# Edge and threshold tests as bytes in the four planes of a word, all made by VectorE, with one fp32 transpose for four column tiles

## Chip, core and metric

The kernel runs on one core of one Trainium2 chip. The metric is the device time of one execution in microseconds (us). The engines are TensorE (PE in the profile; PEld is its weight load), VectorE (DVE), ScalarE (ACT), GpSimd (POOL) and SyncE (SP), which issues most DMAs.

## What is computed

N is 4096 rows of x with F = 128 features, adj is a 4096 x 4096 matrix of zeros and ones, mostly zeros but for its first rows and columns. Two layers follow one another, each on a layer norm of its input and each added to it. The first is graph attention with two uses of the attention matrix U:

```python
feat_1 = x @ a[:F]; feat_2 = x @ a[F:]
e = leaky_relu(feat_1 + feat_2.T, 0.2)
U = softmax(where(adj > 0, e, -9e15), axis=1)
prop_u = U @ x                       # first pass over U
rowsum = sum(U * 0.5 * U, axis=1)
... # feat from x, prop_u, rowsum; soft threshold
pu = U @ feat                        # second pass over U
... # out from feat, pu, rowsum, h0
```

The second layer is a mixture of 8 experts (128 to 256 to 128, exact gelu), of which each row takes the two with the largest logits.

## The kernel before

exp(leaky_relu(f1 + f2)) is a product of a factor of the row and a factor of the column, one pair of factors where f1 + f2 is positive and another where it is negative. So U @ x becomes two sums with 0/1 masks: over the edges with -f1 < f2 (g = 0, positive) and over the others (g = 1, negative). A mask carries the power of two of the column's factor; the rest of the factor is multiplied into v, which holds x for each g as an fp16 high and low part (256 columns). `sq` holds the squares of the factors for the row sums.

A superblock `s` is four row tiles (SB = 4, W = 512 rows); there are S = 8, and T = 32 column tiles. The **first phase** takes one superblock after the other:

- SyncE brings adj in chunks of four row tiles by four column tiles (1 MB, two buffers). `next_chunks` issues a chunk when the edge test of the chunk two before has been made.
- The edge test adj > 0 is made in bf16: ScalarE takes three of the four row tiles (`edge_signs`, L451), VectorE the fourth (L602).
- TensorE transposes them, 128 x 128 at a time, eight for a pair of column tiles (`turn`, L998).
- VectorE makes a code of 0, 1 or 2 for each pair (`codes`, L670): the threshold test thr < f2 plus the transposed edge from PSUM, written as one byte to `edges`, which keeps all codes in SBUF.
- From the code ScalarE makes the positive mask (`positive_masks`, L459, Relu with a scale and a bias) and VectorE the negative one (`negative_masks`, L681, is_equal and mult). They go to `ring`, which has four places of one column tile each.
- TensorE multiplies: for each column tile, row tile and g one matmul of 256 columns (`sums`, L1014) and one of six columns for the squares (L1018), on the same mask as weights.

At the end of a superblock ScalarE evacuates and scales (`evacuate`, L470), VectorE reads the squares (`read_squares`, L698) and combines (`combine`, L690), and GpSimd finishes the rows of that superblock beside the next one (`finish_rows`, L342 to L400). In the first superblock v is made as well: ScalarE the high parts (L482), VectorE three low parts for each pair of tiles (`low_parts`, L659), GpSimd the fourth quarter (L334 to L337). VectorE copies the thresholds of a superblock once (L733).

The **second phase** (`propagate`) reads the codes again, makes masks and multiplies by feat (L1014 alone, two column tiles in each of 16 turns `p`), with the rows' second layer norm, the router and the experts (L1099, L522, L1111, L900) of the superblocks before woven in by hand, each at a fixed `p`. Its first round makes v anew from feat.

Every engine has its own queue in the order written; semaphores tie them together, as `ring_free`, on which the mask makers wait for TensorE:

```python
            def negative_masks(s, jt, pair, p, coded=False):
                for q in range(2):
                    dve.wait_ge(ring_free, pair * 2 + (q + 1))
                    if not coded:
                        dve.wait_ge(code_done, pair * 2 + (q + 1))
                    nc.vector.tensor_scalar(ring[:, 1, (2 * p + q) % 4, :],
                                                  edges[:, ds((jt + q) * N + s * W, W)], 2.0,
                                                  kpow[:, 2, ds(jt + q, 1)], ALU.is_equal, ALU.mult
                                            ).then_inc(neg_ready, 1)
```

Of the kernel before, what the change touches and what calls it, by code (L numbers as in the profile page):

```python
# [26 lines left out]
P = 128  # L27
# [14 lines left out]
HEADROOM = 60.0  # L42
VS = 512.0
QS = 2.0 ** -60
# [11 lines left out]
def program(nc, x, adj, h0, a, temp, gamma, beta, Wr, br, W1, b1, W2, b2, out):  # L56
    with ExitStack() as ctx:
# [3 lines left out]
        def sem(name):  # L61
# [15 lines left out]
        ring = sb("ring", [P, 2, 4, W], BF16)  # L77
# [7 lines left out]
        kpow = sb("kpow", [P, 3, T])  # L85
# [25 lines left out]
        natb = nat[:].bitcast(BF16).rearrange("p (c t w) -> p c t w", c=2, t=SB)  # L111
# [3 lines left out]
        hT = [nat[:, 0:1024].rearrange("p (k w) -> p k w", k=HH),  # L115
              sb("hT1", [P, HH, W])]
        w1s = [part.rearrange("p k (e h) -> p (k e) h", h=H) for part in hT]
        z = sb("z", [P, 2, W], F16)
        bound = sb("bound", [P, 8])
        x2 = sb("x2", [P, SB, F])  # L120
# [37 lines left out]
        gt_done, gt2_done, tp_done, code_done = sem("gt_done"), sem("gt2_done"), sem("tp_done"), sem("code_done")  # L158
        pos_ready, neg_ready, ring_free = sem("pos_ready"), sem("neg_ready"), sem("ring_free")
# [23 lines left out]
        BP = JB // 2  # L183
# [16 lines left out]
        def _(sp):  # L200
# [58 lines left out]
            sp.wait_ge(gt_done, 2 * B * S)  # L259
            sp.wait_ge(gt2_done, 2 * B * S)  # L260
            sp.wait_ge(code_done, 2 * S * PAIRS)
# [12 lines left out]
            with sp.Fori(0, S, 1) as s:  # L274
                sp.wait_ge(out_ready, s + 1)
                sp.dma_start(out_v[:, ds(s * SB, SB), :], x2[:]).then_inc(out_done, 16)
                sp.wait_ge(out_done, s * 16 + 16)
                sp.sem_inc(x2_free, 1)
# [7 lines left out]
        def _(pool):  # L286
# [26 lines left out]
            nc.gpsimd.tensor_scalar(pf[:, 19:21], pf[:, 13:15], QS, None, ALU.mult)  # L313
# [14 lines left out]
            nc.gpsimd.tensor_copy(wts[:, :, 2], pf[:, 11])  # L328
            nc.gpsimd.tensor_tensor(wts[:, :, 1], pf[:, 10], pf[:, 10], ALU.mult)
            nc.gpsimd.tensor_tensor(wts[:, :, 3], pf[:, 11], pf[:, 11], ALU.mult)  # L330
# [25 lines left out]
            def row_scales(s):  # L356
# [5 lines left out]
                nc.gpsimd.tensor_scalar(loc[:, 11], loc[:, 10], 0.5 / QS, None, ALU.mult)  # L362
# [69 lines left out]
        def _(act):  # L432
# [15 lines left out]
            def edge_signs(c, landed):  # L448

                act.wait_ge(adj_in[c], landed)  # L450
                nc.scalar.activation(natb[:, c, 0:SB - 1], adjc[:, c, 0:SB - 1], ACT.Sign).then_inc(gt_done, 1)  # L451

            def positive_masks(s, jt, pair, p, coded=False):

                for q in range(2):
                    if not coded:
                        act.wait_ge(code_done, pair * 2 + (q + 1))
                    act.wait_ge(ring_free, pair * 2 + (q + 1))
                    nc.scalar.activation(ring[:, 0, (2 * p + q) % 4, :],  # L459
                                               edges[:, ds((jt + q) * N + s * W, W)], ACT.Relu,  # L460
                                               bias=kpow[:, 1, ds(jt + q, 1)], scale=kpow[:, 0, ds(jt + q, 1)]
                                         ).then_inc(pos_ready, 1)

            def evacuate(s, pairs, weights):
# [3 lines left out]
                act.wait_ge(ring_free, pairs * 2 + RING)  # L468
# [17 lines left out]
            def step(s, b, prev=None, first=False, last=False):  # L486
                n = s * B + b
                edge_signs(1, n * 16 + 16)
                for p in range(BP):
                    if p == BP // 2 and not last:  # L490
                        edge_signs(0, n * 16 + 32)
# [687 lines left out]
```

## Time and profile before

| what | value |
|---|---|
| median of 3 runs | 924.08 us (923.08 to 1179.57) |
| span of the profiled execution | 924.2 us |
| mean granted TensorE clock | 0.971 |
| busy share | PE 90%, PEld 77%, DVE 79%, ACT 72%, POOL 21% |
| first phase / second phase | up to about 430 us / from there on |
| adj read | 64 issues of 1024 KB, 5.5 us to landing |

The span is from the first to the last instruction of one profiled execution and agrees with the median. A row of a timeline gives the start in us, the length in us, engine, line of the kernel and operation, output and inputs, shape, and how many like instructions in a row were merged into it. In brackets stands the time that the engine was idle ahead of it, and who ended that. The instructions of an engine overlap at their ends, so a distance from start to start is the cost of one, and its length is more. Matmuls overlap in the same way.

### The profile page before, as it was taken

To read this page: it belongs to the slowest core of one execution; us is meant where nothing else is said; L and a number is where in the kernel's file an instruction comes from. 1 tells how busy PE (TensorE), PEld (TensorE's weight loads), DVE (VectorE), ACT (ScalarE), POOL (GpSimd) and SP (SyncE) were. 2 spreads that over 40 slices of the span, in tenths; PEclk is the share of its full clock that TensorE was granted. 3 is DMA by queue.
4 is the path that set the end of the run, shared out by engine and by line. 5 is a ranking of instruction groups with operands and counts; after the bars stand their busy time and mean duration, and the time that the engine had idled before them with its cause. 6 is when DMAs were issued, how large, how long until landed. Compare 5 with 4: busy or idle time off the path is not lost.

```text
span 924.2 us, 27523 instructions
## 1 busy us (share of the span) xinstructions
PE 835.7 (90%) x8931; PEld 715.0 (77%) x8931; DVE 731.0 (79%) x1942; ACT 664.6 (72%) x921; POOL 197.9 (21%) x339
## 2 busy tenths in 40 slices
PE   1658899999999999998698999999999999999978
PEld 1647788888888888887576788888888888788846
DVE  7579999999999999998989676685867758577653
ACT  3378878787878787877677668677676877768543
POOL 2086151515151515151610101001010010101000
PEclk9679999999999999999999999999999999999979
DMA  6144566666666666654020101001010010100000
GB/s 183 60 148 139 186 203 199 203 198 201 201 197 203 194 204 193 195 160 127 24 75 6 36 2 46 1 11 34 11 34 0 11 34 11 34 0 24 22 12 12
DMA packets 58214, 88.60 MB, mean 96 GB/s; under 512 B 2712, under 2 KB 21696, under 8 KB 58176
## 3 DMA queue, kind: packets, MB, share of 16 engines
q1 hardware_dynamic: 56048, 81.82, 28.2%
q0 software_dynamic: 2128, 6.31, 2.3%
q8 instruction: 19, 0.31, 0.1%
q14 instruction: 19, 0.16, 0.1%
HBM read 83.91 MB, written 4.21 MB: 95 GB/s over the span
## 4 chain that ended last, share of the span: by engine, by line
PE 73%; DVE 14%; issue 4%; DVEq 3%; ACT 3%; DMA 1%; POOLq 1%; POOL 1%; SPq 0%; ACTq 0%
PE bank L1014 43%; PE bank L1111 12%; PE bank L1099 7%; PE bank L998 5%; DVE ring L681 3%; DVE v L659 2%; DVE edges L670 2%; DVE identb L880 1%; PE bank L987 1%; PE bank L1018 1%; PE bank L1081 1%; ACT ring L459 1%; DMA edges<-in_x 1%; PE bank L980 1%; DVEq L658 1%
## 5 line engine op out<-in xcount | busy, mean ns | idle before, releaser
L1014 PE MATMUL bank<-v,ring 128*128 128x256 f16 (+1 forms) x4096 | 550.2, 273 | 40.3 <-DVE ring L681 20.3
L459 ACT ACTIVATE ring<-edges,kpow 128x512 bf16 (+1 forms) x512 | 399.4, 809 | 114.4 <-PE bank L1018 39.2
L1014 PEld LDWEIGHTS bank<-v,ring 128*128 128x128 bf16 x4096 | 396.2, 98 | 107.9 <-issue 43.2
L1018 PE MATMUL bank<-sq,ring 128*128 (+1 forms) x2048 | 284.6, 167 | 0.0
L681 DVE TENSOR_SCALAR ring<-edges,kpow 128x512 bf16 (+1 forms) x512 | 249.4, 533 | 15.1 <-PE bank L1014 8.2
L670 DVE SCALAR_TENSOR_TENSOR edges<-thr,f,bank 128x512 f32 (+1 forms) x256 | 177.8, 740 | 22.9 <-PE bank L998 22.4
L1018 PEld LDWEIGHTS bank<-sq,ring 128*128 128x128 bf16 x2048 | 192.2, 96 | 3.6
L900 DVE SCALAR_TENSOR_TENSOR x<-bank,identb,x 128x128 f32<-128x128 f32 x256 | 72.0, 344 | 75.2 <-PE bank L1111 74.7
L1099 PE MATMUL bank<-z,stage 128*128 128x512 f16 x384 | 95.4, 385 | 0.9 <-DVE z L798 0.4
L451 ACT ACTIVATE nat<-stage 128x1536 bf16<-128x1536 f32 x64 | 94.1, 1470 | 0.9 <-DVEq L645 0.9
L998 PE MATMUL bank<-identb,nat 128*128 128x128 bf16 x1024 | 78.7, 220 | 13.5 <-POOLq L325 13.5
L419 POOL DMA_DIRECT2D xs<-in_x x8 | 6.4, 797 | 369.9 <-DVEq L891 304.2
L522 ACT ACTIVATE nat<-bank,bcol,bound 128x512 f32<-128x512 f32 x64 | 46.3, 773 | 40.4 <-PE bank L1099 40.3
L522 ACT ACTIVATE hT<-bank,bcol,bound 128x512 f32<-128x512 f32 x64 | 46.6, 779 | 39.6 <-PE bank L1099 39.6
L998 PEld LDWEIGHTS bank<-identb,nat 128*128 128x128 bf16 x1024 | 59.6, 98 | 15.5 <-issue 13.8
L1111 PEld LDWEIGHTS bank<-stage,nat 128*128 128x128 f32 x512 | 62.8, 193 | 4.8 <-issue 0.3
L1111 PEld LDWEIGHTS bank<-stage,hT 128*128 128x128 f32 x512 | 61.6, 192 | 5.3 <-ACT hT L522 1.8
L1111 PE MATMUL bank<-stage,hT 128*128 128x128 f32 x512 | 62.4, 275 | 1.6 <-ACT hT L522 1.6
L1099 PEld LDWEIGHTS bank<-z,stage 128*128 128x128 f16 x384 | 37.7, 99 | 33.7 <-issue 2.1
L1111 PE MATMUL bank<-stage,nat 128*128 128x128 f32 x512 | 62.8, 276 | 0.0
L342 POOL TENSOR_TENSOR loc<-loc,wts 128x16 f32<-128x16 f32 x8 | 3.4, 419 | 197.3 <-DVEq L692 197.3
L602 DVE TENSOR_SCALAR nat<-stage 128x512 bf16<-128x512 f32 x64 | 27.7, 433 | 3.0 <-issue 2.6
(184 smaller groups left out, 644.7 us busy)
## 6 DMA issues: line engine op xcount, KB each, us to landing
stage<-in_adj SPq DMA_DIRECT2D x64, 1024.0 KB, 5.5
edges<-in_x SPq DMA_DIRECT2D x4, 512.0 KB, 6.0
thr<-thr_dram SPq DMA_DIRECT2D x8, 256.0 KB, 5.5
xs<-in_x SPq DMA_DIRECT2D x8, 256.0 KB, 5.6
feat_dram<-xs SPq DMA_DIRECT2D x8, 256.0 KB, 4.7
xs<-in_x POOLq DMA_DIRECT2D x8, 256.0 KB, 3.3
nat<-in_L_gnn_h POOLq DMA_DIRECT2D x8, 256.0 KB, 4.0
nat<-feat_dram POOLq DMA_DIRECT2D x8, 256.0 KB, 3.8
```

Source lines behind the costliest of these rows:

```text
L451: nc.scalar.activation(natb[:, c, 0:SB - 1], adjc[:, c, 0:SB - 1], ACT.Sign).then_inc(gt_done, 1)
L459: nc.scalar.activation(ring[:, 0, (2 * p + q) % 4, :], edges[:, ds((jt + q) * N + s * W, W)], ACT.Relu, bias=kpow[:, 1, ds(jt + q, 1)], sc ...
L522: nc.scalar.activation(hT[e % 2][:, k, :], hb[k][:], ACT.Gelu, bias=bcol[:, e, k:k + 1], scale=bound[:, 6:7]).then_inc(h_ready, 1)
L602: nc.vector.tensor_scalar(natb[:, c, SB - 1], adjc[:, c, SB - 1], 0.0, None, ALU.is_gt).then_inc(gt2_done, 1)
L670: nc.vector.scalar_tensor_tensor(edges[:, ds(jt * N + s * W, W)], thr[:, 1, :], f2[:, ds(jt, 1)], tp[p % 2][:].bitcast(F16)[:, (q % 2) * W ...
L681: nc.vector.tensor_scalar(ring[:, 1, (2 * p + q) % 4, :], edges[:, ds((jt + q) * N + s * W, W)], 2.0, kpow[:, 2, ds(jt + q, 1)], ALU.is_eq ...
L900: ins = nc.vector.scalar_tensor_tensor(x2[:, t, :], yb[(e + 1) % 2][:, t * F:(t + 1) * F], wf[:, 0, t, e:e + 1], x2[:, t, :], ALU.mult, AL ...
L998: tr = nc.tensor.transpose(tp[p % 2][:].bitcast(BF16)[:, q * W + t * P:q * W + (t + 1) * P], natb[:, (p * 2) // CH % 2, t, k * P:(k + 1) * ...
L1014: mm = nc.tensor.matmul(acc[t][:, g * 2 * F:(g + 1) * 2 * F], lhs, v[:, g, ds(jt + q, 1), :], start=lead and g == 0, stop=False, skip_grou ...
L1018: mm = nc.tensor.matmul(sqb[:, o:o + 6], lhs, sq[:, ds(jt + q, 1), g, :], start=lead and g == 0 and t == 0, stop=False, skip_group_check=True)
L1099: mm = nc.tensor.matmul(hb[k][:], w1[:, i, e, k * P:(k + 1) * P], z[:, j], start=(i + j == 0), stop=(i == 1))
L1111: mm = nc.tensor.matmul(yb[(e + 1) % 2][:, t * F:(t + 1) * F], hT[e % 2][:, k, t * P:(t + 1) * P], w2s[:, e, k, :], start=(k == 0), stop=( ...
```

## The change

- The edge test of a whole chunk (2048 elements in a partition) is one VectorE instruction. It writes 127 or 0 as bytes: the four column tiles of the chunk are the four bytes of a 32-bit word, so that each is a plane of every fourth byte.
- TensorE transposes these words as fp32, four transposes for a chunk, in place of 16 in bf16.
- The threshold test is one VectorE instruction for a column tile (`conditions`), also written as a plane of bytes; it is made a step ahead.
- One VectorE instruction for a chunk makes the code word: (condition xor 0x07) and edge, for all four tiles.
- A mask is one shift and one AND with a constant word of the column (`kword`) on 32-bit words: one instruction makes the masks of two column tiles, as the two bf16 halves of a word. The weights of the matmuls are therefore every second bf16 of `ring`. VectorE makes both signs; ScalarE makes no mask and no edge test any more.
- `ring` has four places of two column tiles each. A step covers four column tiles; the order within a step is codes, conditions of the next step, masks, edge test of the chunk two steps on. The loops over steps are written out. The copy of the thresholds moves to the last step of the superblock before. Powers of two in the factors, and where some tiles lie in SBUF (`hT`, `z`, `x2`, the loaded W1), change with it.

```diff
-HEADROOM = 60.0
-VS = 512.0
-QS = 2.0 ** -60
+VS = 8.0
+QP = 2.0 ** 100
+QN = 2.0 ** 126
...
-        ring = sb("ring", [P, 2, 4, W], BF16)
+        ring = sb("ring", [P, 4, 2, W], U32)
-        kpow = sb("kpow", [P, 3, T])
+        kword = sb("kword", [P, 2, T // 4, 2], U32)
-        natb = nat[:].bitcast(BF16).rearrange("p (c t w) -> p c t w", c=2, t=SB)
+        natw = nat[:, 0:1024].rearrange("p (c t w) -> p c t w", c=2, t=SB)
+        natb = nat[:, 0:1024].bitcast(U8).rearrange("p (c t w b) -> p c t b w", c=2, t=SB, b=CH)
+        condw = nat[:, 1024:2048].bitcast(U32).rearrange("p (c w) -> p c w", c=2)
+        condb = nat[:, 1024:2048].bitcast(U8).rearrange("p (c w b) -> p c b w", c=2, b=CH)
+        words = edges[:].bitcast(U32)
+        halves = ring[:].bitcast(BF16).rearrange("p r g (w l) -> p r g l w", l=2)
+        freed = words.rearrange("p (j n) -> p j n", n=N)[:, :, 0:W]
+        hT = [nat[:, 0:1024].rearrange("p (k w) -> p k w", k=HH), freed[:, 0:2].bitcast(F32)]
+        w1s = [nat[:, 0:1024].rearrange("p (e h) -> p e h", h=H),
+               thr[:].rearrange("p k (e h) -> p (k e) h", h=H)]
...
-                    sp.wait_ge(gt_done, s * (2 * B) + (2 * b + c - 1))
-                    sp.wait_ge(gt2_done, s * (2 * B) + (2 * b + c - 1))
+                    sp.wait_ge(gt_done, s * NB + (2 * b + c - 1))
...
+            def step(s, J, prev=None, first=False, last=False):
+                if first:
+                    high_parts(xn, J * CH, QUARTERS[0:3])
+                    high_parts(xn, J * CH + 2, QUARTERS[0:3])
+                if prev is not None:
+                    evacuate(prev, s * PAIRS, row_weight)
...
-                nc.vector.tensor_scalar(natb[:, c, SB - 1], adjc[:, c, SB - 1], 0.0, None,
-                                        ALU.is_gt).then_inc(gt2_done, 1)
+                nc.vector.tensor_scalar(natb[:, c], adjc[:, c].rearrange("p t (b w) -> p t b w", b=CH), 0.0, 127.0,
+                                        ALU.is_gt, ALU.mult).then_inc(gt_done, 1)
             edge_signs(0, 16)
+            edge_signs(1, 16)
...
+            def conditions(c, J):
+                for k in range(CH):
+                    ins = nc.vector.tensor_scalar(condb[:, c, k], thr[:, 1, :], f2[:, CH * J + k:CH * J + k + 1],
+                                                  127.0, ALU.is_lt, ALU.mult)
+                ins.then_inc(cond_dve, 1)
+            def codes(s, J):
+                n = s * NB + (J + 1)
+                dve.wait_ge(tp_done, n)
+                dve.wait_ge(cond_dve, n)
+                nc.vector.scalar_tensor_tensor(words[:, ds(s * W + J * N, W)], condw[:, J % 2], 0x07070707,
+                                               tp[J % 2][:].bitcast(U32), ALU.bitwise_xor,
+                                               ALU.bitwise_and).then_inc(code_done, 1)
+            def masks(s, half, p):
+                J, h = p // 2, p % 2
+                shifts = ((7, ALU.logical_shift_left), (1, ALU.logical_shift_right)), (
+                    (10, ALU.logical_shift_left), (2, ALU.logical_shift_left))
+                dve.wait_ge(ring_free, half + 1)
+                for g in range(2):
+                    by, op = shifts[g][h]
+                    ins = nc.vector.tensor_scalar(ring[:, p % 4, g], words[:, ds(s * W + J * N, W)], by,
+                                                  kword[:, g, J, h:h + 1], op, ALU.bitwise_and)
+                ins.then_inc(masks_ready, 1)
...
+            def step(s, J, prev=None, first=False, last=False):
+                codes(s, J)
+                if J == NB - 1 and not last:
+                    thresholds(s + 1)
+                if not (last and J == NB - 1):
+                    conditions((J + 1) % 2, (J + 1) % NB)
+                dve.wait_ge(code_done, s * NB + (J + 1))
+                for p in (2 * J, 2 * J + 1):
+                    masks(s, s * PAIRS + p, p)
+                    if first:
+                        low_parts(xn, 2 * p, p + 1, (), QUARTERS[0:3]).then_inc(v_done, 1)
+                if not (last and J >= NB - 2):
+                    edge_signs(J % 2, s * (8 * NB) + 16 * ((J + 2) // 2 + 1))
+                if prev is not None:
+                    read_squares(s)
+                    combine(prev, prev * SB, row_weight).then_inc(combined, 1)
+                if J == 1 and not first:
+                    invert_sums(s - 1)
...
-                        negative_masks(s, 2 * p, (s + S) * PAIRS + p, p, coded=True)
+                        masks(s, (s + S) * PAIRS + p, p)
-                    if tail is None and p in (6, 8, 10, 11):
-                        split_weights((6, 8, 10, 11).index(p))
+                    if tail is None and p in (4, 5, 6, 8):
+                        split_weights({4: 2, 5: 3, 6: 0, 8: 1}[p])
...
+            def turn(c, n):
+                pe.wait_ge(gt_done, n)
+                for t in range(SB):
+                    tr = nc.tensor.transpose(tp[c][:, t * P:(t + 1) * P], natw[:, c, t], ident[:])
                 tr.then_inc(tp_done, 1)
+            def sums(s, half, p, first, squares, before=0):
+                pe.wait_ge(masks_ready, half + 1)
+                for l in range(2):
+                    jt = p // 2 * CH + p % 2 + 2 * l
...
+                            lhs = halves[:, p % 4, g, l, t * P:(t + 1) * P]
...
-                    mm.then_inc(ring_free, 1)
+                mm.then_inc(ring_free, 1)
+            def step(s, J, last=False):
+                if not (last and J >= NB - 2):
+                    pe.wait_ge(code_done, s * NB + (J + 1))
+                    turn(J % 2, s * NB + (J + 3))
+                pe.wait_ge(v_done, 2 * J + 2)
+                pe.wait_ge(quarter_done, 2 * J + 2)
+                for p in (2 * J, 2 * J + 1):
+                    sums(s, s * PAIRS + p, p, p == 0, True)
...
-                            pe.wait_ge(v2_done, p + 1)
+                            pe.wait_ge(v2_done, p // 2 * 2 + 2)
```

## Rows read from the trace of the kernel before

**Rows 1.** The page, part 1: busy us, share, instructions

```profile
PE 835.7 (90%) x8931; PEld 715.0 (77%) x8931; DVE 731.0 (79%) x1942; ACT 664.6 (72%) x921; POOL 197.9 (21%) x339
```

**Rows 2.** Windows: stretch, length, busy us of PE, PEld, DVE, ACT, POOL; PEclk, DMA

```profile
43.80:103.00 59.20, 42.68 (x578) 36.42 (x579) 53.33 (x121) 47.23 (x85) 35.63 (x65) 0.88 0.50 164
...
286.70:332.70 46.00, 43.64 (x645) 38.71 (x642) 42.66 (x81) 36.77 (x45) 16.92 (x29) 1.00 0.63 200
...
432.00:479.00 47.00, 38.62 (x313) 32.83 (x311) 44.75 (x127) 34.06 (x65) 20.94 (x32) 0.94 0.09 27
...
600.00:700.00 100.00, 99.03 (x820) 83.61 (x819) 69.55 (x234) 74.79 (x104) 4.82 (x6) 1.00 0.07 21
```

**Rows 3.** Timeline of PE at 231 and at 496 us

```profile
231.83 0.61 PE L998 MATMUL bank<-identb,nat 128*128 128x128 bf16 x8
...
232.27 0.27 PE L1014 MATMUL bank<-v,ring 128*128 x1
...
234.43 0.61 PE L998 MATMUL bank<-identb,nat 128*128 128x128 bf16 x8
...
496.25 0.60 PE L1061 MATMUL bank<-ident,t 128*128 128x128 f32 x4
496.69 0.49 PE L1014 MATMUL bank<-v,ring 128*128 128x256 f16 x3
```

**Rows 4.** Timeline of DVE, 100 to 111 us, about one superblock's end

```profile
100.66 0.87 DVE L659 SCALAR_TENSOR_TENSOR v<-edges,mant,v 128x128 f16<-128x128 f32 x3
101.44 1.67 DVE L681 TENSOR_SCALAR ring<-edges,kpow 128x512 bf16<-128x512 uint8 x4
103.03 0.42 DVE L733 COPY thr<-thr 128x512 f32<-128x512 f32 x1
103.67 0.43 DVE L602 TENSOR_SCALAR nat<-stage 128x512 bf16<-128x512 f32 x1 [0.22 <-issue]
104.01 2.72 DVE L670 SCALAR_TENSOR_TENSOR edges<-thr,f,bank 128x512 f32 x4
106.65 0.88 DVE L681 TENSOR_SCALAR ring<-edges,kpow 128x512 bf16 x2
107.44 0.20 DVE L698 TENSOR_REDUCE loc<-bank 128x16 f32<-128x48 f32 x1
...
110.07 0.43 DVE L602 TENSOR_SCALAR nat<-stage 128x512 bf16<-128x512 f32 x1 [0.21 <-issue]
```

**Rows 5.** Timeline of DVE: copies of the thresholds

```profile
43.85 0.43 DVE L733 COPY thr<-thr 128x512 f32<-128x512 f32 x1 [2.72 <-DMA thr<-thr_dram]
...
286.74 0.42 DVE L733 COPY thr<-thr 128x512 f32<-128x512 f32 x1
...
332.69 0.42 DVE L733 COPY thr<-thr 128x512 f32<-128x512 f32 x1
```

**Rows 6.** Timeline of DVE at 40 us: two integer operations

```profile
39.90 0.20 DVE L637 TENSOR_SCALAR edges<-edges 128x64 uint32<-128x64 uint32 x1 [1.33 <-ACT edges L509]
40.00 0.19 DVE L638 TENSOR_SCALAR edges<-edges 128x64 uint32<-128x64 uint32 x1
```

**Rows 7.** Timeline of DVE and POOL, 122 to 129 us

```profile
122.33 1.04 POOL L389 TENSOR_TENSOR t<-t,loc 128x512 f32<-128x512 f32 x1
122.40 1.26 DVE L681 TENSOR_SCALAR ring<-edges,kpow 128x512 bf16 x1
...
124.70 1.27 POOL L394 TENSOR_TENSOR xs<-xs,t 128x512 f32<-128x512 f32 x1
124.90 1.35 DVE L681 TENSOR_SCALAR ring<-edges,kpow 128x512 bf16 x1
...
127.54 2.09 POOL L398 TENSOR_SCALAR t<-xs 128x512 f32<-128x512 f32 x1 [0.16 <-issue]
127.58 1.25 DVE L681 TENSOR_SCALAR ring<-edges,kpow 128x512 bf16 x2
```

**Rows 8.** Timeline of PE: its first sums

```profile
54.57 0.39 PE L1014 MATMUL bank<-v,ring 128*128 128x256 f16 x1 [1.66 <-POOLq L338]
```

More of the change, by code:

```diff
@@ L182, in program @@
         PAIRS = T // 2
-        BP = JB // 2
+        NB = T // CH
         FG = (0, JB, T - SB, T)
@@ L446, in _ @@
                 nc.scalar.activation(xnt[:, g * W:(g + 1) * W], bank[g % 7][:], ACT.Copy).then_inc(copied[1], 1)
[L448 to L462, printed above, removed]
             def evacuate(s, pairs, weights):
@@ L709, in row_scale, with thresholds @@
                 return cc[:, ds(s * SB + t, 1), 1]
-            def step(s, b, prev=None, first=False, last=False):
-                n = s * B + b
-                for p in range(BP):
-                    if p == 0:
-                        edge_signs(1, n * 16 + 16)
-                    if p == BP // 2 and not last:
-                        edge_signs(0, n * 16 + 32)
-                    codes(s, b, n, p)
-                    if first:
-                        low_parts(xn, b * JB + 2 * p, b * BP + p + 1, (),
-                                  QUARTERS[0:3]).then_inc(v_done, 1)
-                    if p:
-                        negative_masks(s, b * JB + 2 * (p - 1), n * BP + (p - 1), p - 1)
-                    if prev is not None and p == 1:
-                        read_squares(s)
-                        combine(prev, prev * SB, row_weight).then_inc(combined, 1)
-                    if prev is not None and p == 2:
-                        invert_sums(prev)
-                negative_masks(s, b * JB + 2 * (BP - 1), n * BP + (BP - 1), BP - 1)
-            def superblock(s, first=False, last=False):
+            def thresholds(s):
                 dve.wait_ge(thr_in, s * 16 + 16)
@@ L734, in superblock @@
                 dve.drain().then_inc(thr_free, 1)
-                step(s, 0, None if first else s - 1, first=first)
-                if first:
-                    for b in range(1, B):
-                        step(s, b, first=True)
-                    return
-                with dve.Fori(1, B - 1 if last else B, 1) as b:
-                    step(s, b)
-                if last:
-                    step(s, B - 1, last=True)
+            def step(s, J, prev=None, first=False, last=False):
[16 more added lines that the diff above has]
+                    invert_sums(s - 1)
+            def superblock(s, first=False, last=False):
+                step(s, 0, None if first else s - 1, first=first)
+                for J in range(1, NB):
+                    step(s, J, first=first, last=last)
+            thresholds(0)
+            conditions(0, 0)
             superblock(0, first=True)
@@ L1017, in sums @@
                                 o = (t * 2 + g) * 6
[L1018 removed]
+                                mm = nc.tensor.matmul(sqb[:, o:o + 6], lhs, sq[:, jt, g, :],
                                                       start=lead and g == 0 and t == 0, stop=False,
                                                       skip_group_check=True)
[L1021 to L1038 removed]
+                mm.then_inc(ring_free, 1)
[7 more added lines that the diff above has]
+                    sums(s, s * PAIRS + p, p, p == 0, True)
+            def superblock(s, last=False):
+                for J in range(NB):
+                    step(s, J, last=last)
             turn(0, 1)
[L1041 removed]
+            turn(1, 2)
             pe.wait_ge(f1_ready, 1)
```

129 lines of the change are left out of this document (36 added, 93 removed).

## Prediction

> **What bounds the kernel now.** I read the page first: TensorE is busy 90% of the span, VectorE 79%, ScalarE 72% [rows 1]. That is an average over two phases, so the second view is the table of windows [rows 2]. In the second phase (600 to 700 us) TensorE is busy 99.03 of 100 us and VectorE 69.55: TensorE alone sets the time there. In one superblock of the first phase (286.7 to 332.7 us) TensorE has 43.64 of 46.0 us, VectorE 42.66 and ScalarE 36.77: two engines lie within a microsecond of each other, and the changed code belongs to both. The two copies of the thresholds, one for each superblock, stand 45.95 us apart [rows 5]; eight such superblocks make the first phase, the first one longer because v is made beside it.
>
> The third view is the timeline of TensorE [rows 3]. From the end of one group of eight transposes to the next lie 16 pairs of a 256-column matmul and a 6-column one: 234.43 less 232.27 is 2.16 us, 0.135 a pair. Eight bf16 transposes take 232.27 less 231.83, 0.44 us. A superblock has 16 such groups of 2.60 us: 41.6 us, so TensorE stands still for some 4 us of the 45.95.
>
> The fourth view is VectorE's timeline, read by the distance from start to start [rows 4]. Four codes (L670) take 106.65 less 104.01, 0.66 each. A mask (L681) takes the difference of four and two, 1.67 less 0.88, over two: 0.395. The edge test on L602 takes 0.34 (103.67 to 104.01). The same 512 elements thus go at two rates. The slow one: 128 elements with a scalar for each partition take 0.265 (three low parts in 0.79, 100.66 to 101.44), 512 take 0.66, so 1.03 ns an element. Half of that gives 0.133 + 512 x 0.515 ns = 0.397, which is the mask. A scalar for each partition costs 0.055 more than a constant (0.395 against 0.34).
>
> **The change, part by part.** *ScalarE* loses all of its masks and edge tests. It is busy 47.23 of 59.2 us in the first superblock and 36.77 of 46.0 in a later one, below VectorE in both, and in phase two its masks lie beside a TensorE that is 99% busy [rows 2]. Nothing is gained there but waits.
>
> *TensorE* transposes four column tiles as four fp32 words instead of 16 bf16 tiles. Four fp32 transposes that the kernel already makes take 496.69 less 496.25, 0.44 us [rows 3], against 2 x 0.44 now. A step of four column tiles goes from 5.20 to 32 x 0.135 + 0.44 = 4.76 us, a superblock from 41.6 to 38.1. This is only worth something if VectorE keeps up.
>
> *VectorE*, for a step of four column tiles: one edge test of 2048 elements instead of one of 512, 0.34 + 1536 x 0.515 ns = 1.13 at the fast rate (2.18 at the slow one); four conditions written as every fourth byte, 4 x 0.395 = 1.58 (slow: 4 x 0.66 = 2.64); one code with a constant for scalar, reading PSUM, 0.66 - 0.055 = 0.60; four masks by shift and AND over 32-bit words, 4 x 0.395 = 1.58. Integer operations already run at the fast rate: two on 64 words start 0.10 us apart [rows 6], where 64 elements at the slow rate would add 0.03 to that. The sum is 4.90 us at the fast rate; before it was 4 x 0.66 + 4 x 0.395 + 0.34 = 4.56. No row shows byte writes at a stride at the fast rate. I take fast, since L681 reads bytes at it [rows 4] and a stride of four bytes touches the words in order; the slow ends go into a rival.
>
> So eight steps are 39.2 us. The rest of a superblock stays: the block from the read of the squares to the next edge test, 110.07 less 107.44, 2.6 us, and the copy of the thresholds, 0.64 (103.03 to 103.67) [rows 4], with 0.1 for a reciprocal. Together 42.5 us. VectorE is now behind TensorE's 38.1, and sets the pace.
>
> **Collisions with GpSimd** come on top, and they decide. GpSimd finishes the rows of the superblock before beside this work, 16.92 us of it [rows 2]. A mask that starts under its tensor_tensor instructions takes 1.26 instead of 0.485 (0.88 less 0.395) under one of 1.04 us, 1.35 under one of 1.27 [rows 7, 4]: 0.78 and 0.87 lost. Under the 2.09 us of L398 two masks take 1.25 instead of 0.88: only 0.37. The code L670, which runs at the slow rate and reads one operand from PSUM, isn't held. There are six tensor_tensor instructions of this size in a superblock (L387 to L400); three are met now, and with L398 and the short ones on L381 VectorE loses some 3.3 us. Fast-rate work is 1.92 of 4.56 us of a step now (42%) and will be 4.30 of 4.90 (88%). If all six are met it is 6 x 0.9 + 0.37 + 0.4 = 6.2; three of six at 42% would be nearly all at 88%, less what falls under a code, 5.4. I take 5.8, with ends of 3.3 (as many as now) and 7.
>
> The Trainium skill speaks more strongly against this change: "SBUF — State Buffer", section "SBUF: two separate sides", has a VectorE instruction in a two-port mode and a GpSimd instruction exclude each other for the whole length of whichever started first. By that rule the loss would be 0.88 x 16.92 = 14.9 us a superblock; L398 in [rows 7] doesn't bear it out, since two masks run inside its 2.09 us at a loss of 0.37.
>
> A superblock then takes 42.5 + 5.8 = 48.3 us against 45.95: +2.4, seven times, +16.8. Does VectorE wait as well? Its masks of a step need the sums of two steps earlier, which TensorE ends 4.76 us after the step that fed them; the ring now holds four half steps, so that is some 2 us early. Its edge test now stands behind the masks, and TensorE's turn for the step after next is queued behind that, ahead of its own sums; TensorE thus follows VectorE step by step and never gets ahead. At the end of a superblock TensorE's last sums (4.76) run beside VectorE's next step (4.90): no added wait. The reciprocal for GpSimd moves behind a whole step, so GpSimd waits some 2.5 us longer; its rows are wanted only at the end of the superblock, with 16.92 us of work in 48.
>
> *First superblock.* Each step also has six low parts, 6 x 0.265 = 1.6. From the thresholds at 43.85 [rows 5] (their copy has to be over and a first set of conditions made, 2.2 us): 8 x 6.5 + 0.6 for the next thresholds, 5 for collisions with the quarters of v that GpSimd makes, 2 because TensorE now starts after two quarters instead of one (it waits for one at 54.57 now [rows 8]), and one step more of 4.9 until the squares are read: 110.6 against 107.44 [rows 4], +3.1.
>
> *Prologue.* The second edge test ahead of the row sums (1.1 us) and the few more instructions on 32 to 64 elements lie in front of waits of VectorE for TensorE and the thresholds: nothing, or 1 us if those waits were gone.
>
> *Second phase.* VectorE makes the same two masks for each pair of column tiles at the same rate, TensorE the same matmuls, so a round is unchanged. In the first pass over v (432 to 479) VectorE is busy 44.75 of 47.0 us [rows 2], and that work stays; the wider ring may give back 1 to 3 us, and waiting for two pairs of v at a time takes 1 to 2. I take -0.5. The DMAs are the same in number and size, and are released by the edge test of the chunk two before, as now.
>
> Sum: 16.8 + 3.1 - 0.5 = +19.4 on the span of 924.2 us, which is the median of the runs (924.08): **944 us**. With 3.3 and 7 us of collisions, it is 7 x 2.5 = 17 less and 8 more: 927 to 952; TensorE's granted clock was 0.94 in the pass from 432 to 479, where it often waits for VectorE [rows 2]; it may lose some in the same way here, for which I give 10 us more.
>
> **The rivals.**
> (a) The bytes are written at the slow rate. A step is 4.90 + 1.05 + 1.06 = 7.0, the superblock 56.1 + 3.3 + some 2 of collisions = 61.4: +15.5 x 7, and +17 in the first: 1050. With one of the two, about 1000. For it: no row has such a write. Against: the rate held for byte reads.
> (b) The weights of the matmuls, now every second bf16, load more slowly. A pair of 0.135 leaves 0.027 for the small matmul. Twice that is hidden behind VectorE (8 x 5.6 = 45). If a load took as long as a 256-column matmul (0.108), a step would be 32 x 0.216 + 0.44 = 7.35, the superblock 58.8 and 1 at its end: +13.9 x 7, 1020. The Trainium skill, "TensorE: Matmul & The Clock Gate", section "Weight-path perf modes — Fast Weight Load (FWL) and DoubleRow", has fast loads read 32 bits at a time and names strided patterns as allowed; no run here shows it.
> (c) GpSimd holds VectorE for all of its time (the lock above): 42.5 + 14.9 = 57.4, +11.4 x 7 and more in the first, 1010.
> (d) On the other side: GpSimd's instructions fall beside the codes and the long edge tests and wait there themselves. Without collisions a superblock takes 42.5: -3.4 x 7 + 3.1 - 0.5 = 903. It is faster by over 2% only below 0.4 us of collisions in a superblock. Against it: 3.3 us are lost already.
>
> **How the numbers follow.** Forecast 0.66, (a) 0.16, (b) 0.05, (c) 0.04, (d) 0.09. Two per cent, about what a measurement of this kernel can tell from no change, is 18.5 us, so the forecast lies at the border: of its 0.66 I put 0.36 above 942.6 and 0.30 below. Slower 0.36 + 0.16 + 0.05 + 0.04 = 0.61; of (d) 0.06 is faster and 0.03 the same: same 0.33, faster 0.06. The range from 915 to 1020 leaves out most of (a) and the lower part of (d), some 0.19; the likeliest case alone is 927 to 962.
>
> **What would show it.** In the changed trace: four fp32 transposes in 0.44 us; conditions and masks 0.395 apart and the edge test 1.13, alone; masks stretched to some 1.3 us under L387 to L400; thresholds 48 us apart; VectorE busy nearly all of the first phase and TensorE under 85%, waiting for the edge test or the masks; rounds of the second phase as now. Conditions 0.66 apart would be (a), pairs above 0.135 (b). The prediction is wrong on the fast side if fewer than three collisions are left in a superblock, and on the slow side if VectorE is found waiting for TensorE.

## The result, and the profile after

The changed kernel takes 969.08 us (median of four executions, 957.35 to 978.86) against 923.58: a ratio of 1.045 (95% interval 1.039 to 1.052), a loss of 45 us between the medians and of 42 by the ratio. The forecast was 944, a loss of 20: the direction was right, the size less than half. The profiled execution took 957.35 us, its span is 31.4 us longer than that of before. The executions of the changed kernel differ by some 2%, where those of before that ran beside the experiments lie between 922 and 926; the reason for that is about half of what was missed.

The page and the windows come first, as in [rows 1, 2]. Page, part 1, of after:

```profile
PE 827.9 (87%) x8163; PEld 702.4 (74%) x8163; DVE 778.8 (81%) x2007; ACT 190.7 (20%) x345; POOL 241.4 (25%) x341
```

Windows of after: one superblock of the first phase, and 100 us of the second:

```profile
286.70:336.50 49.80, 42.45 (x544) 36.70 (x544) 48.73 (x89) 1.57 (x4) 20.90 (x30) 0.93 0.58 184
632.00:732.00 100.00, 99.94 (x827) 84.69 (x826) 70.37 (x238) 30.57 (x45) 5.17 (x6) 1.00 0.07 21
```

The second phase, once under way, is as before: TensorE alone, 99.94 of 100 us. In the superblock VectorE is now busy 48.73 of 49.8 us and TensorE 42.45, at a granted clock of 0.93 where it was 1.00: nearly all of the loss lies in the first phase, and VectorE sets the pace there.

VectorE's timeline answers to [rows 4, 5], read from start to start:

```profile
250.94 0.46 DVE L709 COPY thr<-thr 128x512 f32<-128x512 f32 x1
251.53 1.70 DVE L657 TENSOR_SCALAR nat<-thr,f 128x512 uint8<-128x512 f32 x4
253.12 1.66 DVE L678 TENSOR_SCALAR ring<-edges,kword 128x512 uint32 x4
254.70 1.38 DVE L585 TENSOR_SCALAR nat<-stage 128x2048 uint8<-128x2048 f32 x1
255.98 0.67 DVE L666 SCALAR_TENSOR_TENSOR edges<-nat,bank 128x512 uint32 x1
256.57 1.69 DVE L657 TENSOR_SCALAR nat<-thr,f 128x512 uint8<-128x512 f32 x4
...
259.74 1.38 DVE L585 TENSOR_SCALAR nat<-stage 128x2048 uint8<-128x2048 f32 x1
261.12 0.21 DVE L694 TENSOR_REDUCE loc<-bank 128x16 f32<-128x48 f32 x1
...
263.93 0.69 DVE L666 SCALAR_TENSOR_TENSOR edges<-nat,bank 128x512 uint32 x1 [0.39 <-issue]
...
300.69 0.43 DVE L709 COPY thr<-thr 128x512 f32<-128x512 f32 x1
```

Four conditions take 253.12 less 251.53, 1.59 us, four masks 1.58, a code 0.59, all as forecast; byte planes are written at the fast rate. The edge test takes 255.98 less 254.70, 1.28, not 1.13. A step is 259.74 less 254.70, 5.04 us. From one copy of the thresholds to the next are 49.75 us, before 45.95.

TensorE's timeline, as [rows 3, 8]:

```profile
60.05 0.39 PE L1003 MATMUL bank<-v,ring 128*128 128x256 f16 x1 [5.26 <-DVE v L649]
...
251.35 0.64 PE L989 MATMUL bank<-ident,nat 128*128 128x128 f32 x4
251.82 0.27 PE L1003 MATMUL bank<-v,ring 128*128 128x256 f16 x1
...
256.14 0.66 PE L989 MATMUL bank<-ident,nat 128*128 128x128 f32 x4
...
289.18 1.12 PE L989 MATMUL bank<-ident,nat 128*128 128x128 f32 x4 [4.98 <-DVE nat L585]
```

The four fp32 transposes take 0.47, the 32 pairs 256.14 less 251.82, 0.135 each: with weights that are every second bf16 a pair takes no longer than before. TensorE needs 4.79 us of a step of 5.04. Its first sums begin at 60.05, before at 54.57 [rows 8]. Where VectorE is stretched, TensorE stands still (4.98 us ahead of 289.18). From 290 to 292 us its granted clock is then 0.50, the lower of its two levels, and the four transposes at 289.18 take 0.91 us instead of 0.47.

The stretch itself, on VectorE and GpSimd, answers to [rows 7]:

```profile
279.69 4.28 DVE L657 TENSOR_SCALAR nat<-thr,f 128x512 uint8<-128x512 f32 x4
283.87 4.05 DVE L678 TENSOR_SCALAR ring<-edges,kword 128x512 uint32 x4
287.84 1.29 DVE L585 TENSOR_SCALAR nat<-stage 128x2048 uint8<-128x2048 f32 x1
289.02 0.67 DVE L666 SCALAR_TENSOR_TENSOR edges<-nat,bank 128x512 uint32 x1
289.62 2.71 DVE L657 TENSOR_SCALAR nat<-thr,f 128x512 uint8<-128x512 f32 x4
292.22 1.67 DVE L678 TENSOR_SCALAR ring<-edges,kword 128x512 uint32 x4
```
```profile
279.81 1.49 POOL L394 TENSOR_TENSOR t<-t 128x512 f32<-128x512 f32 x1
281.44 1.04 POOL L396 TENSOR_TENSOR t<-t,loc 128x512 f32<-128x512 f32 x1
...
286.63 2.96 POOL L405 TENSOR_SCALAR t<-xs 128x512 f32<-128x512 f32 x1 [0.16 <-issue]
289.74 1.48 POOL L407 TENSOR_TENSOR xs<-xs,t 128x512 f32<-128x512 f32 x1
```

Four conditions take 4.18 instead of 1.59, four masks 3.97 instead of 1.58, four conditions 2.60: 6.0 us are lost under GpSimd's six tensor_tensor. VectorE never waits for adj in this execution (no wait ahead of an edge test in the table of waits), and hardly for TensorE (0.5 us once ahead of a mask, 3.4 us in three reads of the squares). The first superblock costs 3.8 us (squares read at 111.26, before 107.44). From there to the last read of the squares are 347.2 us, before 322.0: 25.2 more, 3.8 to 4.4 in each of six superblocks and 1.2 in the last. That makes 29.0 of the 31.4 us. The other 2.4 come in the second phase, whose first pass over v takes 52.6 us from that read to its first combining, before 49.8. What takes another 10 us in most executions is not in this trace.

At the end of this superblock SyncE issues the store of the features and, behind it, the first chunks of the next superblock (one row for two of them):

```profile
291.24 0.40 SPq L236 DMA_DIRECT2D feat_dram<-xs  x1
292.18 3.54 SPq L217 DMA_DIRECT2D stage<-in_adj  x2
```

### The profile page after: what moved, and what is told of

Its sections match the earlier page's. It is cut to its first block, busy times and chain, and to the rows that moved or that the text cites. A ratio compares the mean times of both kernels' runs of the same rounds, so it can differ in the third digit from the quotient of the medians.

```text
span 955.6 us, 21589 instructions
## 1 busy us (share of the span) xinstructions
PE 827.9 (87%) x8163; PEld 702.4 (74%) x8163; DVE 778.8 (81%) x2007; ACT 190.7 (20%) x345; POOL 241.4 (25%) x341
## 4 chain that ended last, share of the span: by engine, by line
PE 55%; DVE 33%; issue 6%; DVEq 3%; DMA 1%; ACT 1%; SPq 0%; ACTq 0%
PE bank L1003 30%; PE bank L1096 11%; DVE ring L678 9%; PE bank L1084 8%; DVE nat L657 7%; DVE nat L585 6%; DVE v L649 3%; DVE edges L666 3%; PE bank L989 1%; PE bank L981 1%; PE bank L1066 1%; DVE t L686 1%; DMA edges<-in_x 1%; DVEq L648 1%; PE bank L974 1%
## 5 line engine op out<-in xcount | busy, mean ns | idle before, releaser
L1003 PE MATMUL bank<-v,ring 128*128 128x256 f16 x4096 | 557.2, 279 | 28.1 <-DVE v L649 16.0
L1007 PE MATMUL bank<-sq,ring 128*128 128x6 bf16 x2048 | 292.7, 171 | 0.0
L678 DVE TENSOR_SCALAR ring<-edges,kword 128x512 uint32 (+1 forms) x512 | 240.5, 523 | 8.8 <-issue 7.6
L894 DVE SCALAR_TENSOR_TENSOR edges<-bank,identb,edges 128x128 f32<-128x128 f32 x256 | 72.0, 344 | 88.3 <-PE bank L1096 87.6
L657 DVE TENSOR_SCALAR nat<-thr,f 128x512 uint8<-128x512 f32 x256 | 136.7, 616 | 1.0
L1084 PE MATMUL bank<-edges,stage 128*128 128x512 f16 x384 | 95.8, 387 | 0.4 <-DVE edges L792 0.4
L585 DVE TENSOR_SCALAR nat<-stage 128x2048 uint8<-128x2048 f32 x64 | 87.0, 1361 | 0.0
L507 ACT ACTIVATE edges<-bank,bcol,bound 128x512 f32<-128x512 f32 x64 | 46.6, 780 | 106.3 <-PE bank L1084 106.3
L1096 PEld LDWEIGHTS bank<-stage,edges 128*128 128x128 f32 x512 | 61.6, 192 | 5.7 <-ACT edges L507 2.2
L1096 PE MATMUL bank<-stage,edges 128*128 128x128 f32 x512 | 62.4, 275 | 2.0 <-ACT edges L507 2.0
```

The source lines that it names most:

```text
L507: nc.scalar.activation(hT[e % 2][:, k, :], hb[k][:], ACT.Gelu, bias=bcol[:, e, k:k + 1], scale=bound[:, 6:7]).then_inc(h_ready, 1)
L585: nc.vector.tensor_scalar(natb[:, c], adjc[:, c].rearrange("p t (b w) -> p t b w", b=CH), 0.0, 127.0, ALU.is_gt, ALU.mult).then_inc(gt_don ...
L657: ins = nc.vector.tensor_scalar(condb[:, c, k], thr[:, 1, :], f2[:, CH * J + k:CH * J + k + 1], 127.0, ALU.is_lt, ALU.mult)
L678: ins = nc.vector.tensor_scalar(ring[:, p % 4, g], words[:, ds(s * W + J * N, W)], by, kword[:, g, J, h:h + 1], op, ALU.bitwise_and)
L894: ins = nc.vector.scalar_tensor_tensor(x2[:, t, :], yb[(e + 1) % 2][:, t * F:(t + 1) * F], wf[:, 0, t, e:e + 1], x2[:, t, :], ALU.mult, AL ...
L1003: mm = nc.tensor.matmul(acc[t][:, g * 2 * F:(g + 1) * 2 * F], lhs, v[:, g, jt, :], start=lead and g == 0, stop=False, skip_group_check=True)
```

## The experiments

The theories, as the expectations name them. V: VectorE sets the pace, by its own work and what GpSimd takes from it. T: TensorE's idle time and halved clock do. L: VectorE and GpSimd exclude each other for all of GpSimd's time. A last one, Q, came from the second execution: SyncE's queue carries VectorE's stretches on to the loading of adj.

**The same kernel once more.**

> The changed kernel once more, unaltered. Its profiled execution took 957.35 us, three others 968 to 979, so some 11 us of the loss are not in the trace at hand. Theory V (VectorE sets the pace: 8 steps of 5.04 us, 3.5 at the superblock's ends, 6.0 lost to GpSimd, 49.8 us a superblock): if this execution comes out near 968, the 11 us stand on VectorE, as longer stretches under GpSimd's instructions (7.5 us a superblock in place of 6.0) with TensorE waiting for it. Theory T (TensorE's granted clock: at half for 3.4 us about once a superblock): VectorE would be found waiting for TensorE, and the stretches under GpSimd stay at 6.0.

Measured 965.68 us (962.99 to 980.08), ratio 1.046 (1.043 to 1.048). In the profiled execution (962.99) one superblock has what the others lack. GpSimd, VectorE and SyncE in it:

```profile
319.13 4.55 POOL L360 TENSOR_SCALAR loc<-loc 128x4 f32<-128x4 f32 x1
...
329.39 4.38 POOL L384 TENSOR_SCALAR loc<-loc 128x4 f32<-128x4 f32 x1 [0.16 <-issue]
```
```profile
319.08 1.71 DVE L657 TENSOR_SCALAR nat<-thr,f 128x512 uint8<-128x512 f32 x4
320.67 1.67 DVE L678 TENSOR_SCALAR ring<-edges,kword 128x512 uint32 x4
322.24 1.39 DVE L585 TENSOR_SCALAR nat<-stage 128x2048 uint8<-128x2048 f32 x1
323.52 0.68 DVE L666 SCALAR_TENSOR_TENSOR edges<-nat,bank 128x512 uint32 x1
...
354.69 1.30 DVE L585 TENSOR_SCALAR nat<-stage 128x2048 uint8<-128x2048 f32 x1 [6.29 <-DMA stage<-in_adj]
```
```profile
348.15 0.40 SPq L236 DMA_DIRECT2D feat_dram<-xs  x1
349.08 0.97 SPq L217 DMA_DIRECT2D stage<-in_adj  x2
```

Two instructions of GpSimd on 128x4 elements, 0.52 and 0.25 us in the mean of the first execution, take 4.55 and 4.38. The first starts 0.05 us after VectorE's conditions and ends at 323.68, 0.16 after the code has begun: it was held while nine fast instructions of VectorE ran without a break. That is not the rule: L360 starts 0.04 to 0.05 us after the first condition in seven superblocks of each execution, and in the other thirteen it takes 0.51 or 0.52, as here in the first execution beside the conditions of 269.55:

```profile
269.58 0.52 POOL L360 TENSOR_SCALAR loc<-loc 128x4 f32<-128x4 f32 x1
```

What decides whether it is held is not shown. The features come some 7 us late, the store of them (348.15) with them, the next chunk of adj stands behind the store in SyncE's queue (349.08), and VectorE waits 6.29 us for its data. Neither theory had this: the stretches of the other superblocks stay at 6.0, against V, and VectorE waits for adj, not for TensorE.

**GpSimd's features left out**, after and before.

```diff
-                nc.gpsimd.tensor_tensor(pu, pu, mu, ALU.add)
-                ... (six tensor_tensor and the clipping)
+                nc.gpsimd.tensor_scalar(xs[:, 0, 0:4], xs[:, 0, 0:4], 1.0, None, ALU.mult).then_inc(feat_ready, 1)
```

> The changed kernel without the work of GpSimd's features on 512 elements (six tensor_tensor and the clipping; prop_u isn't scaled and added, nothing else is left out), so that nothing of it meets VectorE's fast instructions. Theory V: VectorE loses 6.0 us in each of seven superblocks to them, so 42 us are given back: 926 against 968 of the other executions, 915 if the comparison falls at 957; thresholds 43.8 us apart. Theory T: the clock's halvings and TensorE's late turns stay, so at most 20 us are given back. Theory L (each holds the other off for its whole length): 14.9 us a superblock would be freed, of which TensorE (8 x 4.79 and some 2) lets about 9 through: 905 or less.

> The control: the same work of GpSimd left out of the kernel before. Theory V: 3.3 us a superblock were lost there, TensorE needs 41.6 of the 42.65 left, so up to 7 x 3.3 = 23 us are given back: 901 to 906. Theory L: no more either, as TensorE has only 4 us to give. If nothing is given back (920 or more), VectorE's stretches did not set the pace of the kernel before, and the 3.3 us that the forecast counted there were hidden.

Measured after: 920.32 us (907.97 to 931.43), ratio 0.995 (0.993 to 0.998), where 926 was expected by V. In the profiled execution, the shortest of ten (907.97), the copies of the thresholds stand 43.88 us apart, as V has it; L's 905 was not reached:

```profile
277.04 0.45 DVE L696 COPY thr<-thr 128x512 f32<-128x512 f32 x1
...
320.92 0.41 DVE L696 COPY thr<-thr 128x512 f32<-128x512 f32 x1
```

The control: 905.86 us, ratio 0.981 (0.979 to 0.983), 18 us less than before and where V has it. GpSimd's features cost the old kernel 18 us and the new one 45 (966 to 920). Of the 49 us between the two profiled executions of the new kernel (957 and 908), 42.5 lie between the first and the last read of the squares, as 7 x 6.0 has it, and 7 behind it, where the last features lie beside the second phase.

**The edge test ahead of the masks.**

```diff
+                if not (last and J >= NB - 2):
+                    edge_signs(J % 2, s * (8 * NB) + 16 * ((J + 2) // 2 + 1))
                 dve.wait_ge(code_done, s * NB + (J + 1))
                 for p in (2 * J, 2 * J + 1):
                     masks(s, s * PAIRS + p, p)
-                if not (last and J >= NB - 2):
-                    edge_signs(J % 2, s * (8 * NB) + 16 * ((J + 2) // 2 + 1))
```

> The changed kernel with the edge test ahead of the masks of its step in place of behind them (the same instructions, another order). Theory V: VectorE's work is the same, so the time stays within 5 us of the changed kernel, 957 to 973, though TensorE gets its turn 1.6 us earlier and its idle time of 4 to 5 us ahead of one turn in each superblock moves or shrinks. Theory T: that idle time and the halved clock behind it cost 10 to 25 us: 945 to 955.

Measured 1025.41 us (1012.85 to 1034.43), ratio 1.106 (1.099 to 1.113): far from both. The same instructions in another order cost 60 us. GpSimd, VectorE and SyncE in one superblock of the profiled execution (1034.43):

```profile
300.29 4.52 POOL L360 TENSOR_SCALAR loc<-loc 128x4 f32<-128x4 f32 x1
...
305.35 4.50 POOL L367 COPY cc<-loc 128x4 f32 x1
...
310.29 4.61 POOL L371 TENSOR_TENSOR loc<-loc 128x4 f32<-128x4 f32 x1 [0.15 <-issue]
...
315.66 4.26 POOL L377 TENSOR_SCALAR loc<-loc,coe 128x4 f32<-128x4 f32 x1 [0.18 <-issue]
```
```profile
341.10 1.30 DVE L585 TENSOR_SCALAR nat<-stage 128x2048 uint8<-128x2048 f32 x1 [19.01 <-DMA stage<-in_adj]
```
```profile
334.17 0.40 SPq L236 DMA_DIRECT2D feat_dram<-xs  x1
335.11 0.97 SPq L217 DMA_DIRECT2D stage<-in_adj  x2
```

What happened once above now happens four times in most superblocks: the features are stored 41.7 us after the combining began (292.48), in the changed kernel 29.4 (261.88 to 291.24), and VectorE waits 19.01 us for a chunk that stands behind their store; the six such waits (one of 5.5, five of 18 to 19) add to 99.4 us. This is theory Q.

**The store and the load of x on ScalarE's queue**, with the order of the change, with the edge test first, and without the features.

```diff
 # SyncE, superblock(s)
-                    rows(s - 1)
-                    store_features(s - 1)
 # ScalarE: after evacuate(s - 1), and at the end of superblock(s)
+                    act.wait_ge(feat_out, s * 16)
+                    act.dma_start(xs[:], x_v[:, ds((s - 1) * SB, SB), :]).then_inc(xs_in, 16)
+                    act.wait_ge(feat_ready, s)
+                    act.dma_start(feat_v[:, ds((s - 1) * SB, SB), :], xs[:]).then_inc(feat_out, 16)
```

> The changed kernel, with the store of the features and the load of x moved from SyncE's queue to ScalarE's, so that no chunk of adj stands behind the store, which waits for GpSimd. VectorE's and GpSimd's instructions are unaltered. Theory Q (small GpSimd instructions are held for 4.3 to 4.6 us by VectorE's unbroken run of conditions, masks and edge test; where that makes the features late, SyncE can't issue the next chunk and VectorE waits for its data): the superblocks take 49.8 us in every execution, no wait ahead of an edge test, all executions within 4 us and the median at 953 to 958 against 966 now. Rival C (the spread of 958 to 980 comes from TensorE's clock): median and spread stay as they are.

> The order with the edge test ahead of the masks, which took 1025 us with a wait of some 18 us for a chunk in six superblocks, with the same move of the two DMAs to ScalarE's queue. Theory Q: GpSimd is still held for 4.5 us four times in a superblock, but no chunk waits for it; superblocks of 49.8 us, 952 to 960. Rival: the order itself costs (TensorE gets its masks 1.3 us later), then over 980 stay, with VectorE waiting for TensorE.

> The kernel without the work of GpSimd's features (which took 908 to 931 us, 43.8 us a superblock in the profiled execution), with the same move of the two DMAs. Nothing else is left out. Theory Q: the spread goes, median 904 to 909, so the whole price of GpSimd's features, beside what the queue costs, is 49 us or 7 us a superblock. Rival C: the spread and a median of 918 to 920 stay.

Measured 956.06 us (954.12 to 962.41; ratio 1.036, 1.031 to 1.041), 959.76 (954.33 to 964.72; 1.036, 1.032 to 1.040) and 907.93 (906.93 to 913.06; 0.983, 0.980 to 0.987). All three medians are where Q puts them. The edge test first gives back 66 us of its 101, though GpSimd is still held for over 4 us 19 times in the profiled execution (24 times before the move): no chunk waits for it any more. In place of that VectorE waits 17.1 us once, for the stored features at the start of the second phase. The executions of the first kernel lie 8 us apart, not within 4, so a part of the spread isn't explained. Without the features a superblock is 6.0 us shorter, not 7, and the kernel 48; the rest lies behind the superblocks.

**A slow instruction between edge test and masks**, on the order that has the edge test first, with the DMAs on SyncE's queue.

```diff
+                nc.vector.scalar_tensor_tensor(scr[:, J % 2], colmean[:], 1.0, colmean[:], ALU.mult, ALU.max)
```

> The order with the edge test ahead of the masks, with the DMAs on SyncE's queue (1025 us, GpSimd held four times for 4.5 us in a superblock, 18 us of waiting for a chunk), and one more VectorE instruction a step between edge test and masks: a scalar_tensor_tensor of 128 elements into a scratch tile, which runs at the slow rate (0.265 us for the like of it). It computes nothing that is used. Theory H (a GpSimd instruction that starts under VectorE's fast ones gets in at the next slow one): the holds of 4.3 to 4.6 us split, none over 3.2 us (conditions and edge test, 2.9), and the chunk comes earlier: 985 to 1015 us, though VectorE has 0.27 x 64 = 17 us more to do. Rival W (GpSimd gets in only where VectorE waits on a semaphore, ahead of the code): holds of 4.6 us and more stay, 1025 to 1045.

Measured 994.24 us (one execution), within H's range, with 17 us more work than the kernel at 1025. Holds of an instruction on 128x4 elements for over 2.5 us fall from 26 to 8, and the waits for a chunk from 99.4 to 39 us. GpSimd and VectorE where it got in, then GpSimd where it did not:

```profile
351.26 2.99 POOL L361 TENSOR_SCALAR loc<-loc 128x4 f32<-128x4 f32 x1
```
```profile
351.23 1.70 DVE L658 TENSOR_SCALAR nat<-thr,f 128x512 uint8<-128x512 f32 x4
...
354.10 0.26 DVE L722 SCALAR_TENSOR_TENSOR scr<-colmean 128x128 uint8<-128x128 f32 x1
```
```profile
246.46 4.89 POOL L378 TENSOR_SCALAR loc<-loc,coe 128x4 f32<-128x4 f32 x1 [0.18 <-issue]
```

A hold ends 0.15 us after the slow instruction begins, which no wait precedes, so W is out. But four holds of 4.5 to 4.9 us remain in two superblocks, where H allowed none over 3.2: the short slow instruction lets GpSimd in often, not always. Why not always stays open.

**The bytes of the edge test in order.**

```diff
-                nc.vector.tensor_scalar(natb[:, c], adjc[:, c].rearrange("p t (b w) -> p t b w", b=CH), 0.0, 127.0,
+                nc.vector.tensor_scalar(natw[:, c].bitcast(U8), adjc[:, c], 0.0, 127.0,
```

> The changed kernel with the two DMAs on ScalarE's queue (956 us), with the bytes of the edge test written in order instead of to every fourth byte (the tiles of a word are then mixed up; the work is the same). The edge test was forecast at 1.13 us and takes 1.19 to 1.28. If the stride costs the difference, it falls to 1.13 and a superblock by about 1 us, 946 to 950. If it is not the stride, it stays at 1.19 to 1.28, 953 to 959.

```profile
252.67 1.22 DVE L587 TENSOR_SCALAR nat<-stage 128x2048 uint8<-128x2048 f32 x1
253.81 0.69 DVE L668 SCALAR_TENSOR_TENSOR edges<-nat,bank 128x512 uint32 x1
```

From start to start 1.14 us, as forecast for it: the stride costs the 0.05 to 0.14. The time, 952.03 (one execution), is 4 us less, not the 6 to 10 expected: from copy to copy of the thresholds some superblocks take 49.0 us, others still 49.5 and 49.8. Why is not shown.

**The edge test on ScalarE**, with the two DMAs on ScalarE's queue, and with them on SyncE's.

```diff
+            def edge_signs(c, landed, turned_to):                                  # ScalarE, at the head of a step
+                act.wait_ge(tp_done, turned_to)
+                act.wait_ge(adj_in[c], landed)
+                nc.scalar.activation(natb[:, c], adjc[:, c].rearrange("p t (b w) -> p t b w", b=CH), ACT.Copy,
+                                     scale=127.0).then_inc(gt_done, 1)
```

> The changed kernel with the edge test on ScalarE (a copy scaled by 127, to the same bytes; the first two chunks stay with VectorE) and the two DMAs on ScalarE's queue. Theory V: VectorE's step falls from 5.04 to 3.77 us, below TensorE's 4.79 (32 pairs of 0.135 and four transposes of 0.47), so TensorE sets the pace: 8 x 4.79 and some 2.5 us at the superblock's end, 41 us, with GpSimd's 6 us hidden in what VectorE has left; 885 to 905, faster than both kernels. Rival E (the edge test waits on ScalarE behind the evacuation or the store, or the bytes at a stride are slow on ScalarE, over 4.8 us a chunk): a superblock stays above 46 us, 930 or more.

> The changed kernel with the edge test on ScalarE, with the two DMAs left on SyncE's queue: tells how much of the 887 us of the other version is due to the edge test alone. Theory V with Q: VectorE's run between two codes is 3.2 us in place of 4.5, so GpSimd is held for less, and TensorE, not VectorE, waits last; a chunk is late seldom: 885 to 895. Rival: the edge tests come earlier now, so that SyncE stands at the store of the features sooner and the chunks behind it come late, as with the order that has the edge test first: 900 or more.

With the DMAs on ScalarE's queue 887.22 us (883.58 to 890.47), ratio 0.958 (0.956 to 0.961): faster than both kernels. A superblock in the windows:

```profile
261.90:303.10 41.20, 38.80 (x547) 34.83 (x544) 39.63 (x81) 21.55 (x12) 19.47 (x30) 1.00 0.76 241
```

41.2 us, TensorE 38.80 and VectorE 39.63, the clock back at 1.00. The other kernel with these DMAs on ScalarE's queue takes 956, so 69 us come from the edge test alone. The queue isn't free of charge here either: in one superblock, of 47.3 us, ScalarE waits 10.47 us for GpSimd's features ahead of an edge test, since their store now stands in its own queue. With the DMAs on SyncE's queue it is 951.94 us (947.99 to 954.42), ratio 1.030 (1.026 to 1.033): 65 us apart, where 885 to 895 was expected and only the rival allowed more. ScalarE and SyncE in it:

```profile
238.24 2.48 ACT L481 ACTIVATE nat<-stage 128x2048 uint8<-128x2048 f32 x1 [11.95 <-DMA stage<-in_adj]
```
```profile
231.83 0.40 SPq L236 DMA_DIRECT2D feat_dram<-xs  x1
232.76 0.96 SPq L217 DMA_DIRECT2D stage<-in_adj  x2
```

No instruction is held in this superblock; the features are simply not ready when the chunk would be wanted, and in six superblocks ScalarE waits 12 to 19 us for a chunk behind their store.

## Why the prediction was right and where it failed

- *VectorE takes over the pace from TensorE, and the change loses.* Right, and shown: with the edge test off VectorE and the two DMAs moved, the kernel is faster than before.
- *Conditions, codes and masks, pairs and transposes.* Right within 0.03 us a step each; rivals (a) and (b) fell with that.
- *The edge test at 1.13.* Mis-sized: 1.27 in most steps, 1.19 in some. Eight steps a superblock make about 1 us. The estimate holds for bytes in order; the row it came from (L602) had no stride.
- *Collisions 5.8 a superblock.* 6.0, in part by luck: the six tensor_tensor cost some 1.0 each, not 0.9, and the two small terms (0.37 and 0.4) hardly show. Four masks beside the short instructions of L388 take 1.66 instead of 1.58, and the edge test under L405 1.18.
- *48.3 us a superblock, +3.1 in the first, -0.5 in the second phase.* 49.8, +3.8 and +2.4. Between the reads of the squares the loss is 25.2 where 16.8 were forecast. These terms are 12 us short together, the whole difference of the profiled execution (31.4 against 19.4). Why the first pass of the second phase is longer stays open.
- *The rule on exclusion.* The prediction set aside the Trainium skill's rule ("SBUF — State Buffer", section "SBUF: two separate sides": a VectorE instruction in a two-port mode and a GpSimd instruction shut each other out, and the one that starts first holds the shared ports for its whole instruction) because two masks ran inside the 2.09 us of L398. That row had been read for VectorE alone. GpSimd is the one that is held there: L405, the same instruction, takes 2.96 beside the longer run, and 1.94 where VectorE waits for a chunk (edge test first). The traces agree with the rule as to the kind: GpSimd's tensor_tensor of 1.04 to 1.49 us push VectorE back, and VectorE's run holds GpSimd. They differ in the length: a hold of 4.55 us spans nine instructions, and most small instructions that start under the same run are not held. Its price in the prediction, 14.9 us a superblock, was wrong because it took all of GpSimd's time; the tensor_tensor instructions cost 6.0.
- *The failed step: GpSimd's "rows are wanted only at the end of the superblock", and DMAs "released by the edge test of the chunk two before, as now".* Both leave out SyncE's queue, in which the next superblock's chunk stands behind the store of the features. In the profiled execution the store goes out at 291.24 and the chunk at 292.18 lands some 5.4 us later (the median of its kind), about 1 us ahead of the edge test that reads it, at 298.82. One hold of 4.5 us is more than that: with two of them VectorE waited 6.29 us. The queue costs 10 us in the median (966 to 956 when the DMAs are moved) and makes most of the spread (17 to 22 us, 8 without it). That is about half of what the forecast missed. VectorE waiting for TensorE, its sign of being wrong on the slow side, was not found. Why a hold comes in one execution and not in another stays open.
- *TensorE's clock, 10 us in the range.* In the first phase no run needed it: VectorE waits for adj and hardly for TensorE, and with the edge test on ScalarE and the DMAs moved the granted clock is 1.00 from 153 to 395 us. It wasn't measured by itself, nor in the first pass of the second phase.

## What to carry to other kernels

Before moving work to an engine, read in both directions what its new, unbroken run does to the engine it shares with: who is held, and for how long, and then follow the held engine's last result to the DMA that waits for it and to everything behind that DMA in the same queue. A store that waits for a slow engine doesn't belong in the queue that feeds the fast one, whichever engine issues it. An instruction's price from a like row holds only for the like access pattern: a stride has to be priced by itself.

## What was not expected of the hardware

- A GpSimd instruction on 128x4 elements, mostly 0.2 to 0.5 us, can take 4.3 to 4.6 us when it starts under an unbroken run of VectorE's fast instructions, though the same instruction at the same place mostly doesn't; where that run is 3.2 us (edge test on ScalarE), the holds are 3.0 to 3.4.
- Bytes written at a stride of four by 512-element instructions cost nothing (0.40 each); on 2048 elements 1.19 to 1.28 against 1.14 in order.
- ScalarE takes 2.53 us for the same edge test and VectorE 1.36 (mean lengths), and it still pays, because ScalarE had the time: it is busy 21.55 of 41.2 us with it.
